# First attention: PE turns only the first head's even steps, and odd steps run sum, scores, job

**Profiler page.** One profiled execution on the slowest core, in us unless ns is written; L12 is line 12 of the kernel. 1 busy time (PEld: TensorE's weight loads), 2 busy tenths in 40 slices (PEclk: granted clock), 3 DMA queues, 4 the chain that ended last, 5 costly groups with the idle time before them and its releaser, 6 DMA issues. The chain is left out here.

```text
span 1434.1 us, 22238 instructions
## 1 busy us (share of the span) xinstructions
PE 1264.3 (88%) x7549; PEld 781.0 (54%) x7549; DVE 948.5 (66%) x2407; ACT 693.5 (48%) x1302; POOL 593.0 (41%) x344
## 2 busy tenths in 40 slices
PE   5999999999999999999994999995588886966565
PEld 2455555555555555555553666652366665844444
DVE  4777677677767767767773444446489887264796
ACT  3766666666666666666661222222277773002221
POOL 1766666666666666666670000001023332020143
PEclk9999999999999999999997899996699997575697
DMA  5333535335353353533331000001000001010000
GB/s 170 76 97 100 150 98 151 97 91 149 97 152 98 93 151 96 150 96 94 93 99 40 23 23 23 22 0 32 0 1 2 3 2 27 19 45 0 0 8 22
DMA packets 106382, 96.42 MB, mean 67 GB/s; under 512 B 22556, under 2 KB 103392, under 8 KB 106224
## 3 DMA queue, kind: packets, MB, share of 16 engines
q1 hardware_dynamic: 106274, 95.05, 24.7%
HBM read 26.64 MB, written 1.23 MB: 19 GB/s over the span
## 5 line engine op out<-in xcount | busy, mean ns | idle before, releaser
L529 POOL TENSOR_TENSOR probs<-probs,row_inv 128x1024 f32<-128x1024 f32 x256 | 479.7, 1895 | 235.2 <-DVE row_inv L470 235.2
L465 DVE CUSTOM_DVE_ANT_0 probs<-scores,bias_table 128x1024 f32<-128x1024 f32 x256 | 303.3, 1222 | 192.8 <-PE scores L347 185.8
L538 ACT ACTIVATE probs<-probs,neg_max 128x1024 f32<-128x1024 f32 x256 | 293.5, 1148 | 250.4 <-DVE neg_max L465 250.4
L423 PE MATMUL out_ps<-probsT,v 128*64 128x256 f32 x2048 | 252.2, 389 | 10.2 <-issue 6.1
L347 PE MATMUL scores<-kT,qT 64*128 64x512 f32 x1024 | 254.4, 615 | 4.5 <-DVE neg_max L465 4.5
L423 PEld LDWEIGHTS out_ps<-probsT,v 128*64 128x64 f32 x2048 | 139.0, 138 | 160.1 <-issue 101.8
L478 DVE STREAM_TRANSPOSE flat<-probs 128x1024 f32<-128x1024 f32 x128 | 158.1, 1235 | 3.7 <-DMA probsT<-flat 2.1
L347 PEld LDWEIGHTS scores<-kT,qT 64*128 64x128 f32 x1024 | 88.1, 186 | 120.0 <-issue 104.1
L405 PE MATMUL turned<-ident,probs 128*128 128x128 f32 x1024 | 139.9, 280 | 1.6 <-POOL probs L529 1.6
L405 PEld LDWEIGHTS turned<-ident,probs 128*128 128x128 f32 x1024 | 109.7, 141 | 53.0 <-issue 46.2
L546 ACT ACTIVATE probsT<-turned 128x1024 f32<-128x1024 f32 x128 | 128.3, 1002 | 2.0 <-PE turned L405 2.0
(11 more groups left out here) (272 smaller groups left out, 1621.5 us busy)
## 6 DMA issues: line engine op xcount, KB each, us to landing
probsT<-flat SPq DMA_DIRECT2D x1024, 64.0 KB, 2.0
bias_table<-bias_vec SPq DMA_DIRECT2D x16, 960.0 KB, 7.3
w<-in_L_ffn_w SPq DMA_DIRECT2D x16, 128.0 KB, 2.1
X<-in_L_attn_x SPq DMA_DIRECT2D x2, 512.0 KB, 5.4
w_qkv<-in_L_attn_Wkv SPq DMA_DIRECT2D x16, 64.0 KB, 2.1
w2s<-in_L_ffn_w SPq DMA_DIRECT2D x8, 128.0 KB, 2.2
slot_rows<-rank_dram SPq DMA_DIRECT2D x2, 512.0 KB
out<-X SPq DMA_DIRECT2D x4, 256.0 KB, 2.3
```

The lines of the kernel that those rows point to most:

```text
L423: last = pe.matmul(out_ps[h * DH:(h + 1) * DH, cols], v[:, b, kb, h * DH:(h + 1) * DH], rhs, start=kb == 0, stop=kb == KB - 1)
L465: dve.tensor_tensor_reduce(probs[:, m % RING, h, :], scores[:, h, :], table[:, parity, h, t * P:t * P + SEQ], -1.0, 3e38, ALU.add, ALU.min ...
L529: pool.tensor_tensor(probs[:, m % RING, h, :], probs[:, m % RING, h, :], inv[:, m % RING, h:h + 1].broadcast_to([P, SEQ]), ALU.mult).then_ ...
L538: act.activation(probs[:, m % RING, h, :], probs[:, m % RING, h, :], ACT.Exp, bias=neg_max[:, m % RING, h:h + 1], scale=-1.0, accum_out=su ...
```

**Starting point.**

| | before |
|---|---|
| median of 3 runs | 1434.6 us |
| profiled execution: its own time / span of the profile | 1436.0 / 1434.1 us |
| PE busy over the span | 1264.3 us (88%) |
| DVE busy | 948.5 us (66%) |
| ACT busy | 693.5 us (48%) |
| POOL busy | 593.0 us (41%) |

**Reference program.**

```python
# x: 2 x 1024 x 128, 16 heads of 64, all float32
q = (x @ Wq).reshape(b, n, h, d).transpose(0, 2, 1, 3)
kv = x @ Wkv
k, v = jnp.split(kv, 2, axis=-1)
...
dots = jnp.einsum('bhid,bhjd->bhij', q, k) * scale
dots = dots + _rel_bias(rel_emb, n)[None]
attn = jax.nn.softmax(dots, axis=-1)
out = jnp.einsum('bhij,bhjd->bhid', attn, v)
out = out.transpose(0, 2, 1, 3).reshape(b, n, h * d)
return out @ Wo + bo
```

**Patch.** PE turns head 0 of even steps only. Head 0 of odd steps goes the way of head 1: transposed by DVE in blocks of 32, then moved by DMA. A group now has three such rows (even step head 1, odd step head 0, odd step head 1) in `flat`, still moved by 16 DMAs, each with three rows in place of two. The two tiles of turned rows become one, `probsT`, with four rows per group. On PE an even step runs turn, job, scores, first half of the sum; an odd step runs second half of the sum, scores, job. DVE no longer copies the finished sum out of PSUM (`store_half`); ACT does, after its exponents. The additions of the output projection (`add_out`) take other places in DVE's order.

```diff
+    FLAT_ROWS = 3
+    def flat_rows(m, h):
+        return FLAT_ROWS * (m // 2) + (h if m % 2 == 0 else 1 + h + 1)
...
-        flat = held.enter_context(nc.sbuf_tensor("flat", [P, FLAT_RING, PER_GROUP, QUADS, PER_QUAD], FP32))
-        probsT0 = held.enter_context(nc.sbuf_tensor("probsT0", [P, GROUP_RING, KB, GQ], FP32))
-        probsT1 = held.enter_context(nc.sbuf_tensor("probsT1", [P, GROUP_RING, PER_GROUP, QUADS, PER_QUAD], FP32))
+        flat = held.enter_context(nc.sbuf_tensor("flat", [P, FLAT_RING, FLAT_ROWS, QUADS, PER_QUAD], FP32))
+        probsT = held.enter_context(nc.sbuf_tensor("probsT", [P, GROUP_RING, 2 * PER_GROUP, QUADS, PER_QUAD], FP32))
...
 move(G):
-                sp.wait_ge(flat_turned, PER_GROUP * (G + 1))
+                sp.wait_ge(flat_turned, FLAT_ROWS * (G + 1))
...
-                        sp.dma_start(probsT1[dst * BLOCK:(dst + 1) * BLOCK, G % GROUP_RING, :, src, :],
+                        sp.dma_start(probsT[dst * BLOCK:(dst + 1) * BLOCK, G % GROUP_RING, 1:4, src, :],
                                      flat[src * BLOCK:(src + 1) * BLOCK, G % FLAT_RING, :, dst, :]).then_inc(moved[G % 2], 16)
...
 PE, per step m:
-                u, t = divmod(m, TILE_STEPS)
-                turn_probs(m)
-                if t < COPIES and u + 1 < UNITS:
-                    if t < PROJ:
-                        project(u + 1, t)
-                    else:
-                        project_v(u + 1, t - PROJ)
-                elif t >= COPIES and u >= 1:
-                    project_out(u - 1, t - COPIES)
+                if m % PER_GROUP == 0:
+                    turn_probs(m)
+                    job(m)
+                elif pv_steps(m) is not None:
+                    pv(*pv_steps(m))
                 if m + LOOK < STEPS:
                     qk(m + LOOK)
-                if pv_steps(m) is not None:
+                if m % PER_GROUP == 1:
+                    job(m)
+                elif pv_steps(m) is not None:
                     pv(*pv_steps(m))
...
 DVE, per step m:
+                if u >= 1 and t == COPIES:
+                    add_out(u - 1, 0)
                 if m + LOOK < STEPS:
                     bias_max(m + LOOK, 0)
                     bias_max(m + LOOK, 1)
                     invert_sum(m + LOOK, 0)
-                if m + 1 < STEPS:
-                    turn_flat(m + 1)
+                if (m + 1) % PER_GROUP == 1:
+                    turn_flat(m + 1, 0)
                 if m + LOOK < STEPS:
                     invert_sum(m + LOOK, 1)
-                if pv_steps(m) is not None and pv_steps(m)[1] == 1 and pv_steps(m)[0] % 2 == 1:
-                    store_half(pv_steps(m)[0] // 2)
-                ahead, at = divmod(m + 1, TILE_STEPS)
-                if at >= COPIES and 1 <= ahead < UNITS:
-                    add_out(ahead - 1, at - COPIES)
+                if m + 1 < STEPS:
+                    turn_flat(m + 1, 1)
+                if u >= 1 and t == COPIES + 1:
+                    add_out(u - 1, 1)
...
 ACT, per step m:
-                copy_turned(m)
+                if m % PER_GROUP == 0:
+                    copy_turned(m)
                 if t < COPIES and u + 1 < UNITS:
                     copy_projection(u + 1, t)
                 if m + LOOK < STEPS:
                     for h in range(2):
                         exponent(m + LOOK, h)
+                if pv_steps(m) is not None and pv_steps(m)[1] == 1 and pv_steps(m)[0] % 2 == 1:
+                    store_half(pv_steps(m)[0] // 2)
```

More of the change, by code:

```diff
@@ L401, in turn_probs @@
                 pe.wait_ge(probs_scaled, 2 * m + 1)
-                if m >= 1:
-                    pe.wait_ge(turned_copied, m)
+                if m >= PER_GROUP:
+                    pe.wait_ge(turned_copied, m // PER_GROUP)
                 for kb in range(KB):
@@ L412, in pv @@
                 if part == 0:
-                    pe.wait_ge(turned_copied, PER_GROUP * (G + 1))
+                    pe.wait_ge(turned_copied, G + 1)
                     pe.wait_ge(moved[G % 2], 256 * (G // 2 + 1))
@@ L420, in pv @@
                     for h in range(2):
-                        rhs = (probsT0[:, slot, kb, :] if h == 0 else
-                               probsT1[:, slot, :, :, kb * BLOCK:(kb + 1) * BLOCK])
-                        last = pe.matmul(out_ps[h * DH:(h + 1) * DH, cols], v[:, b, kb, h * DH:(h + 1) * DH], rhs,
+                        last = pe.matmul(out_ps[h * DH:(h + 1) * DH, cols], v[:, b, kb, h * DH:(h + 1) * DH],
+                                         probsT[:, slot, 2 * h:2 * h + 2, :, kb * BLOCK:(kb + 1) * BLOCK],
                                          start=kb == 0, stop=kb == KB - 1)
@@ L426, in pv, with job @@
                     last.then_inc(pv_done, 1)
+            def job(m):
+                u, t = divmod(m, TILE_STEPS)
+                if t < COPIES and u + 1 < UNITS:
+                    if t < PROJ:
+                        project(u + 1, t)
+                    else:
+                        project_v(u + 1, t - PROJ)
+                elif t >= COPIES and u >= 1:
+                    project_out(u - 1, t - COPIES)
             for n in range(PROJ):
@@ L462, in bias_max @@
                 if m >= RING:
-                    dve.wait_ge(probs_turned, m - RING + 1)
+                    if (m - RING) % PER_GROUP == 0 and h == 0:
+                        dve.wait_ge(probs_turned, (m - RING) // PER_GROUP + 1)
+                    else:
+                        dve.wait_ge(flat_turned, flat_rows(m - RING, h))
                 dve.nop(nofuse=True)
@@ L470, in invert_sum, with turn_flat @@
                 dve.reciprocal(inv[:, m % RING, h:h + 1], sums[:, m % RING, h:h + 1]).then_inc(sums_inverted, 1)
-            def turn_flat(m):
+            def turn_flat(m, h):
                 G, s = divmod(m, PER_GROUP)
-                dve.wait_ge(probs_scaled, 2 * m + 2)
+                dve.wait_ge(probs_scaled, 2 * m + h + 1)
                 if s == 0 and G >= FLAT_RING:
                     dve.wait_ge(moved[G % 2], 256 * (G // 2))
[L478 to L486, removed]
+                dve.transpose(flat[:, G % FLAT_RING, 2 * h + s - 1, :, :].rearrange("p q (k j) -> p q k j", j=BLOCK),
+                              probs[:, m % RING, h, :].rearrange("p (k q j) -> p q k j", q=QUADS, j=BLOCK)).then_inc(flat_turned, 1)
             def add_out(u, part):
@@ L500, in _ @@
                     invert_sum(m, h)
-            turn_flat(0)
+            turn_flat(0, 1)
             for m in range(STEPS):
                 u, t = divmod(m, TILE_STEPS)
+                if u >= 1 and t == COPIES:
+                    add_out(u - 1, 0)
                 if m + LOOK < STEPS:
@@ L507, in _ @@
                     invert_sum(m + LOOK, 0)
-                if m + 1 < STEPS:
-                    turn_flat(m + 1)
+                if (m + 1) % PER_GROUP == 1:
+                    turn_flat(m + 1, 0)
                 if m + LOOK < STEPS:
                     invert_sum(m + LOOK, 1)
-                if pv_steps(m) is not None and pv_steps(m)[1] == 1 and pv_steps(m)[0] % 2 == 1:
-                    store_half(pv_steps(m)[0] // 2)
-                ahead, at = divmod(m + 1, TILE_STEPS)
-                if at >= COPIES and 1 <= ahead < UNITS:
-                    add_out(ahead - 1, at - COPIES)
-            store_half(2 * UNITS - 1)
+                if m + 1 < STEPS:
+                    turn_flat(m + 1, 1)
+                if u >= 1 and t == COPIES + 1:
+                    add_out(u - 1, 1)
             for part in range(OUT_PARTS):
@@ L542, in copy_turned, with store_half @@
                 G, s = divmod(m, PER_GROUP)
-                act.wait_ge(probs_turned, m + 1)
-                if s == 0 and G >= GROUP_RING:
+                act.wait_ge(probs_turned, G + 1)
+                if G >= GROUP_RING:
                     act.wait_ge(pv_done, G - GROUP_RING + 1)
-                act.activation(probsT0[:, G % GROUP_RING, :, s * P:(s + 1) * P],
-                               turned[:, :].rearrange("p (a b) -> p a b", b=P), ACT.Copy).then_inc(turned_copied, 1)
+                act.activation(probsT[:, G % GROUP_RING, s, :, :].rearrange("p q (k j) -> p k q j", j=BLOCK),
+                               turned[:, :].rearrange("p (k q j) -> p k q j", q=QUADS, j=BLOCK),
+                               ACT.Copy).then_inc(turned_copied, 1)
+            def store_half(n):
+                b, half = (n // 2) % BATCH, n % 2
+                act.wait_ge(pv_done, 2 * (n + 1))
+                if n % 2 == 0 and n >= 2 * BATCH:
+                    act.wait_ge(out_projected, OUT_PARTS * (n // 2 - 1))
+                hi = SEQ - half * BANK
+                act.activation(OT[:, b, hi - BANK:hi], backwards(out_ps, BANK - 1, BANK), ACT.Copy).then_inc(half_stored, 1)
             def copy_projection(u, n):
@@ L576, in _ @@
                         exponent(m + LOOK, h)
+                if pv_steps(m) is not None and pv_steps(m)[1] == 1 and pv_steps(m)[0] % 2 == 1:
```

(2 more changed lines are left out.)

**After the run.** Run time went up by 3.4%.

The changed kernel takes 1481.3 us (median of 4 runs, 1477.56 to 1487.05) against 1435.05 us before: a ratio of 1.0339, 95% interval 1.031 to 1.0367. It is 46 us slower, all of it in the first attention. The next stage's first matmuls (the router's logits) start at 839.0 us in place of 790.2 us, 48.8 us later; from there to the end both kernels take about as long (641.9 and 643.9 us).

The account below looks back on a forecast made before the run. PE was taken to bound the first attention. 13 units x (4.2 + 0.9 - 3.7) = +18 us, less about 6 gained in the first two units, gave about +12 us: 1447 us, range 1428 to 1463.

Parts of the forecast that it names:

- The wait itself: First projection of a unit waits for DVE's addition to free `proj`: about 4.2 us, in 13 units.
- small waits: Inside a unit, DVE's round of some 10.3 us against PE's 10.43 per pair of steps: about 0.9 us per unit.
- saved turning: First attention, every second turn of eight blocks leaves PE: 3.7 us less per unit.
- 60 us of PE's work: First attention: 64 turns of 0.93 us taken off PE, the bounding engine; a pair of steps then needs 10.43 us.
- The strongest way to the other side: DVE reaches the addition earlier and keeps pace elsewhere: wait about 3 us, kernel about 1422 us; faster overall had chance 0.22.

**Why the prediction was wrong.**

The direction was right (slower, 0.64), the size was not: 1447 us forecast, with 1463 as the upper end, 1481.3 measured.

**The main cause.** The kernel is slower because PE waits at the start of 13 units for the one buffer `proj`, and runs at the lower clock after each wait. The waits are 55.2 us in the changed kernel's trace. With only the last job of each unit moved back ahead of its scores (and DVE's addition with it) the kernel took 1429.5 us, 51.7 less. With the late job and the late addition alone put into the kernel before, and nothing of the turning work changed, it took 1501.7 us, 64.8 more.

**The wait itself was priced well.** The forecast said 4.2 us, 13 times, from the second reciprocal, a transpose and an addition that DVE must still do. Measured: 55.2 / 13 = 4.25 us.

**The step that failed: what a wait costs is more than its length.** The sum took 4.2 us of waiting, 0.9 us of small waits and 3.7 us of saved turning per unit. It priced the matmuls behind each wait at their usual length. They are not: behind one wait the granted clock was 0.56 for 5.5 us, a projection took 2.04 us for 1.02, scores 3.38 us for 1.99. Over eight units of the changed kernel PE was busy 44.2 us per unit, where 45.4 - 3.7 = 41.7 had been forecast: 2.5 us per unit for which the sum had no term. With the wait filled by four more turns of the same blocks the clock stayed at 1.00 and the kernel took 1455.1 us, 26.2 less, 2.0 us for each of the 13 waits. The kernel before, with PE at 176.00 us busy of 176, had shown no such stretch in the attention; but the last slices of its page, where PE idles, show granted clocks down to 0.5, and that was the hint (busy share of PE and granted clock, in tenths):

```profile
PE   5999999999999999999994999995588886966565
PEclk9999999999999999999997899996699997575697
```

**The rest of the error.** A unit took 49.5 us where 45.4 + 1.4 = 46.8 was forecast, 2.7 us more; 13 times that is 35 us, the whole distance from 1447 to 1481. The slow matmuls are 2.5 of it. Another 1.1 us per unit are waits of PE for moved rows behind the loads of bias tables (8.9 us in eight units), for which the forecast had no term either. The small waits for DVE's round, forecast at 0.9 us per unit, hardly came: 0.5 us in eight units.

**A step that failed without showing: that 60 us of PE's work would be 60 us of time.** The forecast held that PE bounds the pair of steps, 11.36 us before and 10.43 after. A second bound stood just below the first, unpriced: SyncE issues 16 DMAs per pair of steps. With the last job put first and all loads of weights and bias tables left out from the third pair of heads on, the kernel took 1409.8 us; SyncE never waited and issued a move every 0.679 us, 10.87 us per pair, and a pair took 10.89. The loads add 2.9 us of issue in eight pairs, 0.36 each. That gives an estimate of 11.23 us per pair, and against 11.36 before it leaves 0.13 x 64 = 8 us to be had from any saving on PE alone. The kernel with only the wait gone had 1436.9 - 1429.5 = 7.4 us (1 to 9 by its interval). In the changed kernel this did not show because PE's waits gave SyncE time to catch up: between 170 and 616 us SyncE waited 42.5 us for DVE's transposes in the changed kernel, and 3.7 us in the kernel with the wait gone. The same bound would explain why taking away 55 us of waiting and 26 us of slow clock brought 52 us and not 81; that division was not tested by itself.

**The strongest way to the other side** was a wait of 3 us and 1422 us. It did not come about; even with the wait for `proj` gone the kernel took 1429.5 us.

**What the reordering was to bring.** With the old order of all steps and the new split of the turning work the kernel took 1427.1 us. That the two halves of a group's sum adjoin gave no gain that can be seen.

What stays open: whether SyncE's 22 pauses of over 1.2 us, which raise the mean distance of its moves from 0.64 to 0.679 us, come from the loading of its program, beside whose DMA packets each of them falls; and how the loads' bytes and their issue time share the 20 us that leaving both out brings (11.3 with the tables alone left out, 8.8 with all loads issued by ScalarE in place of SyncE). Whether fewer, larger moves would lift the bound was not tried.

**What to carry to other kernels.**

When a job is moved behind other work in a step, look at who frees its buffer and at what its engine has still to do before that: here one place in the order, in one step of eight, cost 52 us. Price a wait of the matmul engine as the wait plus slow matmuls behind it (here 4 us and another 2 to 2.5); if it can't be avoided, try harmless matmuls in the gap, which paid for themselves here (26 us). Before work is taken from the busiest engine, count the next bound too, and count the queue that issues DMAs as an engine: number of issues times their spacing, against the period.

**What the runs showed of the hardware that was not expected.**

- A move's issue on SyncE has the same length with 96 KB as with 64 KB: median 598 to 599 ns (changed kernel and its variants) against 597 ns before. For these moves their number set the pace, not their size. But not every DMA takes SyncE as long: the two bias tables of a load, 960 KB each, were issued in 0.91 us together, two moves of 96 KB in 1.25.
- In the changed kernel, waits of 3.95 to 5.6 us at the start of a unit were followed by slow matmuls all 13 times. Shorter ones were sometimes: behind 2.23 us (by the profile) the sum took 5.36 us for 3.67, behind 1.82 us it took 3.67. The length of a wait does not settle it: with the late job alone put into the kernel before, the matmuls behind 3.47 us were slow in 11 of 13 cases, and with the wait filled by turns the sum behind 2.75 us had its usual length.
- PE's extra turns in the gap of the changed kernel, 13 times 3.7 us of work whose result is written over itself, made the kernel 26 us faster.
